# A recurrent block with two layer norms on one core: the two pre-activation products in strips of 64 columns, and another order of the fillers

## The chip, the core and the metric

The kernel runs on one core of a Trainium2 chip. The time is the device time of one execution in microseconds, from the runs of the kernel; a profiled execution gives the trace. TensorE (PE in the rows; PEld is its weight load) does the matmuls, ScalarE (ACT) the tanhs, VectorE (DVE) the norms and the products by element, GpSimd (POOL) one copy per block, and SyncE (SP) issues DMA transfers.

## The reference

For x of 8 sequences, 512 steps and 128 features, a recurrence runs over the steps, and its states are mixed into x; a layer norm follows, then a gated network of 384 hidden units, and a second layer norm:

```
u = x Wi' + bi;  sp = x Ws' + bs
state = tanh(state A' + u_t B') + sp_t;  y_t = state C'      (512 steps, one after the other)
x = layernorm(x + y Wo' + bo)
x = layernorm(x + (silu(x wg') * (x wu')) wd')               (weights are integers / 127)
```

All in f32.

## The kernel before

The 512 steps are cut into 32 blocks of 16; a block has 16 x 8 = 128 columns (8 sequences to a step), so everything that is not the recurrence works on 128 x 128 tiles, and one tile stands for one block.

With h = tanh(...) the recurrence becomes: the pre-activation of step t is A h of step t-1 plus terms of x alone: (B Wi) x of step t, (A Ws) x of step t-1, and a bias. The terms of x are made for a whole block ahead of time, in one of two PSUM banks (`pre`, even and odd blocks), by `pre_x` (L226), `pre_prev_x` (L230) and `pre_bias` (L234). `pre_prev_x` reads x eight columns (one step) further left than `pre_x`. One step of the recurrence is `chain_step` (L219): it waits for the tanh of the step before (`h_ready`), adds A h for 8 columns to its place in the bank, and releases ScalarE's next tanh (`chain_tanh`, L180), which releases the next `chain_step`.

Nearly all matmuls go through `by_columns` (L212): the 128 columns of the weights are cut in two strips of 64 (`WIDE`), each a matmul of its own to its own 64 partitions of the output, written 128*64 in the rows. A matmul of f32 is two passes, so a strip product is four matmuls and four weight loads in the trace. `pre_x` and `pre_prev_x` are single matmuls over all 128 columns (128*128 in the rows), two passes each, and so are the products of the start (L324 to L334) and some of block 0 (L348 to L361) which fold weights together.

TensorE's order is written out by hand: `period` (L286) holds the 16 steps of block k. After each `chain_step` stands a filler, `keep_warm`: a bf16 strip product of zeros whose result nobody reads, of 448 columns (512 in step 7, 224 in step 8). Behind the filler stands one product of other work: the mix of the states of block k-1 (step 0), the three pre-activation products of block k+1 (steps 1 to 3), for block k-2 the residual and the three down products (steps 4 to 7), for block k-1 the transpose of the normalised tile (step 8, with the bias of the next mix), the three gate products (9 to 11) and the three up products (12 to 14), and for block k the product of x into the mix (15). Block 0 is written out apart (L337 to L364).

VectorE works off, in program order for each block: the first norm (`norm1`, 11 operations, after `mix_ready`), the copy of the transpose (`copy_x1T`, which the gates wait for), the second norm of the block before (`norm2`), and the hidden product (`hidden`, L473), which waits for the three gate tanhs that ScalarE does after its tanhs of steps 12 to 14. GpSimd copies x of block k to one of two halves of `x_blk` (`copy_x`, L157), once `x_blk_used` says that the product of x of block k-2 is through; `mix_x` (L244) reads that copy as its weights and waits for it (`x_blk_ready`). SyncE stores one output tile per block. After the last step the tail (L377 on) runs the last block's mix, norms and network without overlap.

Of the kernel before, what the change touches and what calls it, by code (L numbers as in the profile page):

```python
# [25 lines left out]
BATCH, SEQ, D, HIDDEN = 8, 512, 128, 384  # L26
STEPS = 16
BLK = STEPS * BATCH
NBLK = SEQ // STEPS
HT = HIDDEN // D  # L30
# [7 lines left out]
WARM = 448  # L38
# [3 lines left out]
def post_ln_recurrent_block(nc, x_t, w_chain, w_out, bo_row, w_gate_up, w_down, out):  # L42
# [5 lines left out]
    with ctx:  # L48
        def sb(name, shape, dt=fp32):
            return ctx.enter_context(nc.sbuf_tensor(name, shape, dt))  # L50
# [21 lines left out]
        WoC_T = sb("WoC_T", [D, D])  # L72
# [4 lines left out]
        warm = sb("warm", [128, 512], mybir.dt.bfloat16)  # L77
        ones = sb("ones", [128, BLK])
        ident = sb("ident", [128, 128])
        x_blk = sb("x_blk", [D, 2, BLK])  # L80
        h = sb("h", [D, 2, BLK])
        x1 = sb("x1", [BLK, 2, D])
        x1_T = sb("x1_T", [D, BLK])
# [65 lines left out]
        @block.gpsimd  # L149
        def _(pool):  # L150
            nc.gpsimd.memset(ones[:], 1.0).then_inc(consts_ready, 1)
            pool.wait_ge(consts_ready, 1)
            nc.gpsimd.affine_select(out=ident[:], in_=ones[:], compare_op=ALU.is_equal, fill=0.0,
                                    base=0, pattern=[[-1, 128]],
                                    channel_multiplier=1).then_inc(consts_ready, 1)

            def copy_x(k, parity, first=False):  # L157

                if not first:
                    pool.wait_ge(x_blk_used, k - 1)  # L160
                nc.gpsimd.tensor_copy(x_blk[:, parity, :],  # L161
                                      x_sb[:, bass.ds(k * BLK, BLK)]).then_inc(x_blk_ready, 1)

            pool.wait_ge(x_loaded[0], 16)
            copy_x(0, 0, first=True)
            copy_x(1, 1, first=True)
            pool.wait_ge(x_loaded[1], 16)
            with nc.gpsimd.Fori(1, NBLK // 2) as j:
                copy_x(j * 2, 0)
                copy_x(j * 2 + 1, 1)  # L170


        @block.scalar
        def _(act):
            a, b = X_CHUNKS[0]
            act.dma_start(x_sb[:, a:b], x_t[:, a:b]).then_inc(x_loaded[0], 16)
            act.dma_start(wgu_int[:], w_gate_up[:, :]).then_inc(ffn_loaded, 16)
            act.dma_start(wd_int[:], w_down[:, :]).then_inc(ffn_loaded, 16)

            def chain_tanh(k, i, parity):  # L180
                act.wait_ge(z_ready, k * STEPS + i + 1)
                nc.scalar.activation(h[:, parity, i * BATCH:(i + 1) * BATCH],  # L182
                                     pre[parity][:, i * BATCH:(i + 1) * BATCH],
                                     TANH).then_inc(h_ready, 1)

            def gate_tanh(k, j, gate_ps=gate_ps, tile=0):
                act.wait_ge(gate_ready, k + 1 + tile)
                nc.scalar.activation(th[:, j, :], gate_ps[:, j * BLK:(j + 1) * BLK], TANH,  # L188
                                     scale=0.5).then_inc(th_ready, 1)

            def period(k, parity, ffn=True):
                for i in range(STEPS):
                    chain_tanh(k, i, parity)
                    if ffn and 12 <= i < 12 + HT:
                        gate_tanh(k - 1, i - 12)

            period(0, 0, ffn=False)
            period(1, 1)
            with nc.scalar.Fori(1, NBLK // 2 - 1) as j:
                period(j * 2, 0)  # L200
                period(j * 2 + 1, 1)
            period(LAST - 1, 0)
            period(LAST, 1)
            for j in range(HT):
                gate_tanh(LAST, j, gate_ps=last_gate[j], tile=j)
# [3 lines left out]
        def _(pe):  # L209
            mm = nc.tensor.matmul  # L210

            def by_columns(out, weights, moving, start, stop):  # L212

                for c in range(0, D, WIDE):
                    last = mm(out[c:c + WIDE], weights[:, c:c + WIDE], moving, start=start, stop=stop,  # L215
                              skip_group_check=True)
                return last
# [6 lines left out]
                by_columns(pre[parity][:, at:at + BATCH], A_T, rhs, start=False, stop=True).then_inc(z_ready, 1)  # L224

            def pre_x(k, parity):  # L226
                mm(pre[parity][:, 0:BLK], BWi_T, x_sb[:, bass.ds(k * BLK, BLK)],  # L227
                   start=True, stop=False, skip_group_check=True)

            def pre_prev_x(k, parity):  # L230
                mm(pre[parity][:, 0:BLK], AWs_T, x_sb[:, bass.ds(k * BLK - BATCH, BLK)],  # L231
                   start=False, stop=False, skip_group_check=True)

            def pre_bias(parity):  # L234
                by_columns(pre[parity][:, 0:BLK], ident[:], z_wide[:], start=False, stop=True)
# [6 lines left out]
                by_columns(mix_ps[:, 0:D], ident[:], out_rows[:], start=True, stop=False)  # L242

            def mix_x(k, parity):  # L244

                pe.wait_ge(x_blk_ready, k + 1)
                by_columns(mix_ps[:, 0:D], x_blk[:, parity, :], mix_x_T[:], start=False,
                           stop=False).then_inc(x_blk_used, 1)

            def mix_h(parity):  # L250
# [35 lines left out]
            def period(k, parity, ffn_down=2, nxt=True):  # L286


                for i in range(STEPS):
                    chain_step(k, i, parity)  # L290
                    keep_warm(512 if i == 7 else WARM // 2 if i == 8 else WARM)
                    if not ffn_down and 4 <= i < 8:
                        keep_warm(192)
                    if i == 0:
                        mix_h(1 - parity)
                    if i == 1 and nxt:
                        pre_x(k + 1, 1 - parity)
                    if i == 2 and nxt:
                        pre_prev_x(k + 1, 1 - parity)
                    if i == 3 and nxt:  # L300
                        pre_bias(1 - parity)
                    if i == 4 and ffn_down:
                        residual(k - 2, first=(ffn_down == 1))
                    if 5 <= i < 5 + HT and ffn_down:
                        down(k - 2, i - 5)
                    if i == 8:
                        transpose_x1(k - 1, 1 - parity)
                        mix_bias()
                    if 9 <= i < 9 + HT:
                        gate(k - 1, i - 9)  # L310
                    if 12 <= i < 12 + HT:
                        up(i - 12)
                    if i == STEPS - 1:
                        mix_x(k, parity)


            pe.wait_ge(warm_ready, 1)
            for _ in range(6):
# [2 lines left out]


            pe.wait_ge(wc_loaded, 16)
            mm(gate_ps[:, 0:D], Wi, B_T, start=True, stop=True).then_inc(products, 1)  # L324
            mm(up_ps[:, 0:D], Ws, A_T, start=True, stop=True).then_inc(products, 1)
            pe.wait_ge(wide_ready, 2)
            mm(pre[0][:, 0:BLK], B_T, bi_wide[:], start=True, stop=False, skip_group_check=True)
            mm(pre[0][:, BATCH:BLK], A_T, bs_wide[:, 0:BLK - BATCH], start=False, stop=False,
               skip_group_check=True)
            pe.wait_ge(folded, 1)  # L330
            pe.wait_ge(x_loaded[0], 16)
            mm(pre[0][:, 0:BLK], BWi_T, x_sb[:, 0:BLK], start=False, stop=False, skip_group_check=True)
            pe.wait_ge(folded, 2)
            mm(pre[0][:, BATCH:BLK], AWs_T, x_sb[:, 0:BLK - BATCH], start=False, stop=True,  # L334
               skip_group_check=True).then_inc(z_ready, 1)

            for i in range(1, STEPS):  # L337
                chain_step(0, i, 0)
                keep_warm(WARM // 2 if i in (11, 15) else WARM)
                if i in (6, 7, 10, 12, 13, 14):  # L340
                    keep_warm(192)
                if i == 1:
                    pre_x(1, 1)
                if i == 2:
                    pre_prev_x(1, 1)
                if i == 3:
                    pe.wait_ge(consts_ready, 2)
                    mm(mix_ps[:, 0:BLK], A_T, bs_wide[:], start=True, stop=False)  # L348
                if i == 4:
                    mm(mix_ps[:, 0:BLK], B_T, bi_wide[:], start=False, stop=True).then_inc(products, 1)  # L350
                if i == 5:
                    pe.wait_ge(wo_loaded, 32)
                    mm(gate_ps[:, 0:D], C, Wo_T, start=True, stop=True).then_inc(products, 1)
                if i == 8:
                    pe.wait_ge(folded, 3)
                    pre_bias(1)
                if i == 9:
                    pe.wait_ge(folded, 4)
                    mm(up_ps[:, 0:D], Ws, WoC_T[:], start=True, stop=True).then_inc(products, 1)
                if i == 11:  # L360
                    mm(down_ps[:, 0:D], bs_wide[:], WoC_T[:], start=True, stop=True).then_inc(products, 1)  # L361
            pe.wait_ge(folded, 6)
            mix_bias()
            mix_x(0, 0)  # L364
# [251 lines left out]
```

## Time and profile before

| | |
|---|---|
| Time, median of 3 runs | 331.11 us (331.07 to 336.0) |
| Profiled execution | 331.4 us, span of its instructions 329.7 us |
| TensorE busy | 322.9 us (98%), fillers included; weight loads 239.0 us |
| VectorE busy | 193.8 us (59%) |
| ScalarE busy | 108.6 us (33%) |
| GpSimd busy | 10.1 us (3%) |
| Issue to landing of the large load of x (1920 KB) | 10.0 us |

A busy TensorE says little here, since fillers count as busy; how far two tanhs of the recurrence are apart says how long a step takes. In a row of the trace, "[0.39 <-PE pre_odd L215]" means that the engine stood idle for 0.39 us before the instruction, and that a matmul to `pre_odd` ended that wait. L215 is the line in `by_columns` that all strip products have.

### The profile page before, as it was taken

Reading aid. Unit: us, or ns where it says so; the run is one execution under the profiler, and the core shown is the slowest. Engines: PE = TensorE matmul, PEld = TensorE weight load, DVE = VectorE, ACT = ScalarE, POOL = GpSimd, SP = SyncE. Lnnn points to the kernel's source line nnn. Section 1 sums busy time; section 2 is a strip of 40 time slices with the busy share of each in tenths; the row PEclk is TensorE's granted clock in tenths of the full one; section 3 lists DMA queues with packets and bytes.
Section 4 is the critical chain, followed back from the end, with each engine's and each line's share of the span. In section 5 each row is a group of like instructions: output and inputs, shape, how many; then the busy total and the mean of one; then the engine's idle time right before and its main releaser. Section 6 shows DMA issues by size and latency. Waiting matters only on the chain.

```text
span 329.7 us, 13899 instructions
## 1 busy us (share of the span) xinstructions
PE 322.9 (98%) x5184; PEld 239.0 (72%) x5184; DVE 193.8 (59%) x815; ACT 108.6 (33%) x609; POOL 10.1 (3%) x38
## 2 busy tenths in 40 slices
PE   8999999999999999999999999999999999999993
PEld 5567777777777777777777777777777777777672
DVE  1234665565676556567556557655656755555675
ACT  2223333333333332333333333333333333333320
POOL 1000000000000000000000000000000000000000
PEclk9999999999999999999999999999999999999999
DMA  6300000000000000000000000000000000000000
GB/s 222 162 2 2 12 10 10 9 1 8 8 8 8 8 0 8 8 8 8 8 8 0 8 8 8 8 8 0 8 8 8 8 8 8 0 8 10 10 11 16
DMA packets 5629, 5.43 MB, mean 16 GB/s; under 512 B 624, under 2 KB 5232, under 8 KB 5488
## 3 DMA queue, kind: packets, MB, share of 16 engines
q1 hardware_dynamic: 5184, 4.53, 4.2%
q10 hardware_dynamic: 432, 0.72, 0.6%
q8 instruction: 10, 0.16, 0.2%
q14 instruction: 3, 0.02, 0.0%
HBM read 3.15 MB, written 2.10 MB: 16 GB/s over the span
## 4 chain that ended last, share of the span: by engine, by line
PE 96%; DVE 2%; DMA 1%; issue 0%; ACT 0%; DVEq 0%
PE warm_ps L215 32%; PE pre_even L215 12%; PE pre_odd L215 12%; PE down_ps L215 8%; PE gate_ps L215 7%; PE mix_ps L215 6%; PE up_ps L215 6%; PE x1T_ps L215 2%; PE pre_odd L227 2%; PE pre_odd L231 2%; PE pre_even L231 2%; PE pre_even L227 2%; DMA wc<-w_chain 1%; DVE rs L437 0%; ACT h L182 0%
## 5 line engine op out<-in xcount | busy, mean ns | idle before, releaser
L215 PE MATMUL warm_ps<-warm 128*64 128x448 bf16 (+4 forms) x1078 | 189.9, 353 | 1.3 <-DVE warm L504 1.3
L182 ACT ACTIVATE h<-pre_even 128x8 f32<-128x8 f32 x256 | 45.5, 178 | 106.2 <-PE pre_even L215 103.2
L182 ACT ACTIVATE h<-pre_odd 128x8 f32<-128x8 f32 x256 | 45.5, 178 | 101.4 <-PE pre_odd L215 101.4
L215 PE MATMUL pre_odd<-h,wc 128*64 128x8 f32 x1024 | 72.1, 209 | 0.2
L215 PE MATMUL pre_even<-h,wc 128*64 128x8 f32 x1020 | 71.9, 210 | 0.3 <-ACT h L182 0.3
L215 PEld LDWEIGHTS pre_even<-h,wc 128*64 128x64 f32 x1020 | 52.0, 135 | 22.3 <-ACT h L182 2.3
L215 PEld LDWEIGHTS pre_odd<-h,wc 128*64 128x64 f32 x1024 | 52.3, 135 | 21.9 <-ACT h L182 2.2
L215 PEld LDWEIGHTS warm_ps<-warm 128*64 128x64 bf16 x1078 | 63.3, 113 | 2.8 <-DVE warm L504 1.3
L468 DVE COPY x_T<-x1T_ps 128x128 f32<-128x128 f32 x32 | 9.3, 292 | 69.2 <-PE x1T_ps L215 69.2
L437 DVE SCALAR_TENSOR_TENSOR rs<-rs 128x1 f32<-128x1 f32 x192 | 42.1, 219 | 6.8
L215 PE MATMUL gate_ps<-x_T,wgu 128*64 128x128 f32 x376 | 38.1, 281 | 0.0
L215 PE MATMUL down_ps<-wd,hid 128*64 128x128 f32 x384 | 36.7, 273 | 0.0
L215 PE MATMUL up_ps<-x_T,wgu 128*64 128x128 f32 x376 | 36.5, 273 | 0.0
L444 DVE SCALAR_TENSOR_TENSOR rs<-rs 128x1 f32<-128x1 f32 x192 | 30.5, 159 | 6.5
L215 PEld LDWEIGHTS down_ps<-wd,hid 128*64 128x64 f32 x384 | 27.4, 138 | 5.2
L215 PEld LDWEIGHTS up_ps<-x_T,wgu 128*64 128x64 f32 x376 | 27.2, 138 | 4.3
L215 PEld LDWEIGHTS gate_ps<-x_T,wgu 128*64 128x64 f32 x376 | 24.4, 137 | 8.0 <-DVE x_T L468 5.1
L475 DVE SCALAR_TENSOR_TENSOR gt<-th,gate_ps 128x384 f32<-128x384 f32 x31 | 17.2, 555 | 20.9 <-ACT th L188 20.9
L188 ACT ACTIVATE th<-gate_ps 128x128 f32<-128x128 f32 x94 | 25.5, 272 | 0.0
L161 POOL COPY x_blk<-x_sb 128x128 f32 (+1 forms) x32 | 9.4, 296 | 288.8 <-PE mix_ps L215 285.9
L479 DVE TENSOR_TENSOR hid<-gt,up_ps 128x384 f32<-128x384 f32 x31 | 17.2, 555 | 1.1
L420 DVE BATCH_NORM_AGGREGATE mv<-stats 128x2 f32<-128x6 f32 x64 | 11.6, 182 | 6.0
(84 smaller groups left out, 260.8 us busy)
## 6 DMA issues: line engine op xcount, KB each, us to landing
out<-y SPq DMA_DIRECT2D x32, 64.0 KB, 1.5
x_sb<-x_t SPq DMA_DIRECT2D x1, 1920.0 KB, 10.0
wgu_int<-w_gate_up ACTq DMA_DIRECT2D x1, 384.0 KB, 4.3
wc<-w_chain SPq DMA_DIRECT2D x1, 257.0 KB, 3.2
wd_int<-w_down ACTq DMA_DIRECT2D x1, 192.0 KB, 6.0
x_sb<-x_t ACTq DMA_DIRECT2D x1, 128.0 KB, 3.4
wo<-w_out SPq DMA_DIRECT2D x1, 128.0 KB, 3.7
bo_rows<-bo_row SPq DMA_DIRECT2D x1, 64.0 KB, 5.9
```

The source lines that it names most:

```text
L161: nc.gpsimd.tensor_copy(x_blk[:, parity, :], x_sb[:, bass.ds(k * BLK, BLK)]).then_inc(x_blk_ready, 1)
L182: nc.scalar.activation(h[:, parity, i * BATCH:(i + 1) * BATCH], pre[parity][:, i * BATCH:(i + 1) * BATCH], TANH).then_inc(h_ready, 1)
L188: nc.scalar.activation(th[:, j, :], gate_ps[:, j * BLK:(j + 1) * BLK], TANH, scale=0.5).then_inc(th_ready, 1)
L215: last = mm(out[c:c + WIDE], weights[:, c:c + WIDE], moving, start=start, stop=stop, skip_group_check=True)
L227: mm(pre[parity][:, 0:BLK], BWi_T, x_sb[:, bass.ds(k * BLK, BLK)], start=True, stop=False, skip_group_check=True)
L231: mm(pre[parity][:, 0:BLK], AWs_T, x_sb[:, bass.ds(k * BLK - BATCH, BLK)], start=False, stop=False, skip_group_check=True)
L420: return signal(nc.vector.bn_aggr(mv[:, n, :], stats[:, n, :]))
L437: return signal(nc.vector.scalar_tensor_tensor(out=t, in0=r, scalar=nh, in1=r, op0=ALU.mult, op1=ALU.mult))
L444: return signal(nc.vector.scalar_tensor_tensor(out=r, in0=t, scalar=1.5, in1=r, op0=ALU.add, op1=ALU.mult))
L468: nc.vector.tensor_copy(x1_T[:], x1T_ps[:, 0:BLK]).then_inc(x1T_copied, 1)
L475: gated = signal(nc.vector.scalar_tensor_tensor(out=gt[:], in0=th[:], scalar=1.0, in1=tiles(gate_ps), op0=ALU.add, op1=ALU.mult))
L479: nc.vector.tensor_tensor(hid[:], gt[:], tiles(up_ps), ALU.mult).then_inc(hid_ready, 1)
```

## The change

`pre_x` and `pre_prev_x` go through `by_columns`, as do the products of the start and of block 0. They read x not from the large tile at an address that depends on k, but from GpSimd's copy, which gets eight more columns on the left: columns 8 to 135 are the block, columns 0 to 127 the block one step earlier. So `pre_x` is now the one that waits for the copy, in the block before the one that the copy belongs to. `mix_x` moves from step 15 to step 9, the gates from steps 9 to 11 to steps 10 to 12, the ups from 12 to 14 to 13 to 15, and ScalarE's gate tanhs from steps 12 to 14 to 13 to 15. The filler of step 8 goes, that of step 7 has 448 columns like the others.

```diff
-        x_blk = sb("x_blk", [D, 2, BLK])
+        x_blk = sb("x_blk", [D, 2, BATCH + BLK])
...
                 nc.gpsimd.tensor_copy(x_blk[:, parity, :],
-                                      x_sb[:, bass.ds(k * BLK, BLK)]).then_inc(x_blk_ready, 1)
+                                      x_sb[:, bass.ds(k * BLK - BATCH, BATCH + BLK)]).then_inc(x_blk_ready, 1)
...
-            copy_x(0, 0, first=True)
+            nc.gpsimd.tensor_copy(x_blk[:, 0, BATCH:BATCH + BLK], x_sb[:, 0:BLK]).then_inc(x_blk_ready, 1)
...
-                    if ffn and 12 <= i < 12 + HT:
-                        gate_tanh(k - 1, i - 12)
+                    if ffn and 13 <= i < 13 + HT:
+                        gate_tanh(k - 1, i - 13)
...
             def pre_x(k, parity):
-                mm(pre[parity][:, 0:BLK], BWi_T, x_sb[:, bass.ds(k * BLK, BLK)],
-                   start=True, stop=False, skip_group_check=True)
+                pe.wait_ge(x_blk_ready, k + 1)
+                by_columns(pre[parity][:, 0:BLK], BWi_T, x_blk[:, parity, BATCH:BATCH + BLK],
+                           start=True, stop=False)
 
             def pre_prev_x(k, parity):
-                mm(pre[parity][:, 0:BLK], AWs_T, x_sb[:, bass.ds(k * BLK - BATCH, BLK)],
-                   start=False, stop=False, skip_group_check=True)
+                by_columns(pre[parity][:, 0:BLK], AWs_T, x_blk[:, parity, 0:BLK],
+                           start=False, stop=False)
...
             def mix_x(k, parity):
-
-                pe.wait_ge(x_blk_ready, k + 1)
-                by_columns(mix_ps[:, 0:D], x_blk[:, parity, :], mix_x_T[:], start=False,
+                by_columns(mix_ps[:, 0:D], x_blk[:, parity, BATCH:BATCH + BLK], mix_x_T[:], start=False,
                            stop=False).then_inc(x_blk_used, 1)
...
                     chain_step(k, i, parity)
-                    keep_warm(512 if i == 7 else WARM // 2 if i == 8 else WARM)
+                    if i != 8:
+                        keep_warm(WARM)
...
-                    if 9 <= i < 9 + HT:
-                        gate(k - 1, i - 9)
-                    if 12 <= i < 12 + HT:
-                        up(i - 12)
-                    if i == STEPS - 1:
+                    if i == 9:
                         mix_x(k, parity)
+                    if 10 <= i < 10 + HT:
+                        gate(k - 1, i - 10)
+                    if 13 <= i < 13 + HT:
+                        up(i - 13)
...
-            mm(gate_ps[:, 0:D], Wi, B_T, start=True, stop=True).then_inc(products, 1)
+            by_columns(gate_ps[:, 0:D], Wi, B_T, start=True, stop=True).then_inc(products, 1)
...
```

The last two lines stand for eleven products of the start and of block 0 that change in the same way (L324 to L334 and L348 to L361).

## Rows read from the trace of the kernel before

**Rows 1.** The page, part 4: shares of the chain of waits by engine.

```profile
PE 96%; DVE 2%; DMA 1%; issue 0%; ACT 0%; DVEq 0%
```

**Rows 2.** Timeline of ScalarE, mid kernel: start us, duration us, instruction, count, idle before.

```profile
150.11 0.18 ACT L182 ACTIVATE h<-pre_even 128x8 f32<-128x8 f32 x1 [0.44 <-PE pre_even L215]
...
153.50 0.18 ACT L182 ACTIVATE h<-pre_odd 128x8 f32<-128x8 f32 x1 [0.39 <-PE pre_odd L215]
154.06 0.18 ACT L182 ACTIVATE h<-pre_odd 128x8 f32<-128x8 f32 x1 [0.39 <-PE pre_odd L215]
154.91 0.18 ACT L182 ACTIVATE h<-pre_odd 128x8 f32<-128x8 f32 x1 [0.67 <-PE pre_odd L215]
155.76 0.18 ACT L182 ACTIVATE h<-pre_odd 128x8 f32<-128x8 f32 x1 [0.67 <-PE pre_odd L215]
...
158.59 0.18 ACT L182 ACTIVATE h<-pre_odd 128x8 f32<-128x8 f32 x1 [0.39 <-PE pre_odd L215]
159.21 0.18 ACT L182 ACTIVATE h<-pre_odd 128x8 f32<-128x8 f32 x1 [0.45 <-PE pre_odd L215]
159.82 0.18 ACT L182 ACTIVATE h<-pre_odd 128x8 f32<-128x8 f32 x1 [0.44 <-PE pre_odd L215]
```

**Rows 3.** Timeline of all engines, step 1 of the same block: TensorE.

```profile
154.16 0.30 PEld L227 LDWEIGHTS pre_even<-x_sb,prev_x_T 128*128 128x128 f32 x2 [0.20 <-issue]
...
154.57 0.29 PE L215 MATMUL pre_odd<-h,wc 128*64 128x8 f32 x4
```

**Rows 4.** Timeline of all engines, steps 8 and 9 of the same block: TensorE.

```profile
158.39 0.27 PE L215 MATMUL warm_ps<-warm 128*64 128x224 bf16 x2
...
158.49 0.39 PE L215 MATMUL x1T_ps<-ident,x 128*64 128x128 f32 x4
...
158.92 0.24 PE L215 MATMUL pre_odd<-h,wc 128*64 128x8 f32 x4
...
159.27 0.20 PEld L215 LDWEIGHTS gate_ps<-x_T,wgu 128*64 128x64 f32 x4 [0.17 <-DVE x_T L468]
```

**Rows 5.** Timeline of GpSimd: the copy of block 2.

```profile
17.53 0.29 POOL L161 COPY x_blk<-x_sb 128x128 f32 x1 [12.76 <-PE mix_ps L215]
```

**Rows 6.** Timeline of ScalarE in block 0 and the first step of block 1.

```profile
7.02 0.18 ACT L182 ACTIVATE h<-pre_even 128x8 f32<-128x8 f32 x1 [0.39 <-PE pre_even L215]
...
11.26 0.18 ACT L182 ACTIVATE h<-pre_even 128x8 f32<-128x8 f32 x1 [0.67 <-PE pre_even L215]
...
13.81 0.18 ACT L182 ACTIVATE h<-pre_even 128x8 f32<-128x8 f32 x1 [0.67 <-PE pre_even L215]
...
15.13 0.18 ACT L182 ACTIVATE h<-pre_even 128x8 f32<-128x8 f32 x1 [0.58 <-PE pre_even L215]
...
17.47 0.18 ACT L182 ACTIVATE h<-pre_odd 128x8 f32<-128x8 f32 x1 [0.47 <-PE pre_odd L215]
```

**Rows 7.** Timeline of VectorE, mid kernel: the hidden product, the first norm's end.

```profile
153.33 0.55 DVE L479 TENSOR_TENSOR hid<-gt,up_ps 128x384 f32<-128x384 f32 x1
...
156.27 0.41 DVE L450 TENSOR_SCALAR x<-mix_ps,mv,rs 128x128 f32<-128x128 f32 x1
```

**Rows 8.** Timeline of VectorE in block 0: the end of the dequantisation.

```profile
15.57 0.35 DVE L526 TENSOR_SCALAR wd<-wd_int 128x384 f32<-128x384 int32 x1
```

**Rows 9.** Timeline of SyncE: the issue of the large load of x.

```profile
2.20 0.43 SPq L137 DMA_DIRECT2D x_sb<-x_t  x1
```

**Rows 10.** Timeline of TensorE at the start: six fillers, the first two products.

```profile
1.27 2.69 PE L215 MATMUL warm_ps<-warm 128*64 128x496 bf16 x12 [1.27 <-DVE warm L504]
4.04 0.80 PE L324 MATMUL gate_ps<-wc 128*128 128x128 f32 x2
4.63 0.63 PE L325 MATMUL up_ps<-wc 128*128 128x128 f32 x2
```

**Rows 11.** Timeline of VectorE at the end: the last hidden product of the body.

```profile
317.95 0.56 DVE L479 TENSOR_TENSOR hid<-gt,up_ps 128x384 f32<-128x384 f32 x1
```

**Rows 12.** Busy time by engine in a stretch; granted clock (PEclk), DMA last.

```profile
60.00:120.00 60.00, 60.00 (x996) 45.22 (x996) 35.84 (x150) 20.62 (x117) 1.77 (x6) 1.00 0.02 7
```

More of the change, by code:

```diff
@@ L323, in _ @@
             pe.wait_ge(wc_loaded, 16)
-            mm(gate_ps[:, 0:D], Wi, B_T, start=True, stop=True).then_inc(products, 1)
-            mm(up_ps[:, 0:D], Ws, A_T, start=True, stop=True).then_inc(products, 1)
+            by_columns(gate_ps[:, 0:D], Wi, B_T, start=True, stop=True).then_inc(products, 1)
+            by_columns(up_ps[:, 0:D], Ws, A_T, start=True, stop=True).then_inc(products, 1)
             pe.wait_ge(wide_ready, 2)
-            mm(pre[0][:, 0:BLK], B_T, bi_wide[:], start=True, stop=False, skip_group_check=True)
-            mm(pre[0][:, BATCH:BLK], A_T, bs_wide[:, 0:BLK - BATCH], start=False, stop=False,
-               skip_group_check=True)
+            by_columns(pre[0][:, 0:BLK], B_T, bi_wide[:], start=True, stop=False)
+            by_columns(pre[0][:, BATCH:BLK], A_T, bs_wide[:, 0:BLK - BATCH], start=False, stop=False)
             pe.wait_ge(folded, 1)
             pe.wait_ge(x_loaded[0], 16)
-            mm(pre[0][:, 0:BLK], BWi_T, x_sb[:, 0:BLK], start=False, stop=False, skip_group_check=True)
+            by_columns(pre[0][:, 0:BLK], BWi_T, x_sb[:, 0:BLK], start=False, stop=False)
             pe.wait_ge(folded, 2)
-            mm(pre[0][:, BATCH:BLK], AWs_T, x_sb[:, 0:BLK - BATCH], start=False, stop=True,
-               skip_group_check=True).then_inc(z_ready, 1)
+            by_columns(pre[0][:, BATCH:BLK], AWs_T, x_sb[:, 0:BLK - BATCH], start=False, stop=True).then_inc(z_ready, 1)
             for i in range(1, STEPS):
@@ L347, in _ @@
                     pe.wait_ge(consts_ready, 2)
-                    mm(mix_ps[:, 0:BLK], A_T, bs_wide[:], start=True, stop=False)
+                    by_columns(mix_ps[:, 0:BLK], A_T, bs_wide[:], start=True, stop=False)
                 if i == 4:
-                    mm(mix_ps[:, 0:BLK], B_T, bi_wide[:], start=False, stop=True).then_inc(products, 1)
+                    by_columns(mix_ps[:, 0:BLK], B_T, bi_wide[:], start=False, stop=True).then_inc(products, 1)
                 if i == 5:
                     pe.wait_ge(wo_loaded, 32)
-                    mm(gate_ps[:, 0:D], C, Wo_T, start=True, stop=True).then_inc(products, 1)
+                    by_columns(gate_ps[:, 0:D], C, Wo_T, start=True, stop=True).then_inc(products, 1)
                 if i == 8:
@@ L358, in _ @@
                     pe.wait_ge(folded, 4)
-                    mm(up_ps[:, 0:D], Ws, WoC_T[:], start=True, stop=True).then_inc(products, 1)
+                    by_columns(up_ps[:, 0:D], Ws, WoC_T[:], start=True, stop=True).then_inc(products, 1)
                 if i == 11:
-                    mm(down_ps[:, 0:D], bs_wide[:], WoC_T[:], start=True, stop=True).then_inc(products, 1)
+                    by_columns(down_ps[:, 0:D], bs_wide[:], WoC_T[:], start=True, stop=True).then_inc(products, 1)
             pe.wait_ge(folded, 6)
```

## The prediction

> **What bounds the kernel now.** I read the chain of waits first: TensorE holds 96% of it [rows 1]. That doesn't say that its work is the limit, because the fillers are sized to fill every gap. So the next view is ScalarE's order of time: each of the 512 recurrence steps has one tanh of 8 columns, and the distance of two of them is the price of a step. Six plain steps take 153.50 - 150.11 = 3.39 us, 0.565 each [rows 2], whichever strip product of 128 columns (gate, up, hidden mixing) stands in them. This is the loop itself (four small matmuls, tanh, back); a step cannot be shorter, only longer. Four steps of a block are longer [rows 2]: the two that follow the pre-activation products (154.06 to 154.91 to 155.76: 0.85 each), the one with the transpose (158.59 to 159.21: 0.62) and the first gate's (159.21 to 159.82: 0.61). Everything that the change can give in the body is there: 2 x 0.285 + 0.055 + 0.045 = 0.67 us of 9.71 per block.
>
> Then TensorE's own order of time in the long steps. The pre-activation product is the only one in 128-column form there. Its weight load starts after 0.20 us in which nothing holds TensorE that the profile shows, and from its start to the next recurrence matmul it takes 154.57 - 154.16 = 0.41 us [rows 3]. Two strip products, transpose and bias, take 158.92 - 158.49 = 0.43 us together [rows 4], 0.22 each: their loads run under the work before them. 0.20 of waiting and 0.41 - 0.22 = 0.19 of longer work make 0.39, of which some 0.1 filled slack; 0.285 is left in the step.
>
> **Part 1, strips for the two products, 30 blocks.** Removed: two 128-column products, each two passes. Added: two strip products, each four matmuls and four loads. Each of these steps then has what a plain step has: recurrence, filler of 448 columns, one strip product. I price it at 0.565, so 2 x 0.285 = 0.57 per block are gained.
> The product now waits for GpSimd's copy. From block 2 on that copy is started by the mix product of x, which moves from step 15 to step 9: more than seven steps before it is wanted. Eight more columns lengthen a copy by 8/128 of 0.29 us, 0.02. The first use is the tight one: the third copy ran at 17.53 for 0.29 us [rows 5], right after the mix product of block 0; with 0.02 more it will end 0.37 after the first tanh of block 1 (17.47, [rows 6]), and the loads of that step's strip product are due about 0.4 after it, behind its filler's start. That can cost 0 to 0.1 us, once; I take 0, nearest to the moment when the loads start. What waits behind it on TensorE's queue is the next recurrence step. Register arithmetic for x's address leaves TensorE's queue; priced at 0.
>
> **Part 2, the filler order.** Step 8 loses its filler of 224 columns: 158.49 - 158.39 = 0.10 us [rows 4]. Without it, 0.62 would be 0.52, so the step falls to the floor of 0.565: 0.055 gained. The load of the transpose is then not hidden by a filler; even half of the 0.10 given back leaves it at 0.57. Step 7's filler shrinks from 512 to 448 columns: nothing, its step was at the floor already.
> The first gate's step waited 0.17 us for VectorE's copy of the transpose, at the load of 159.27 [rows 4]. The gates start a step later, and the mix product of x, which waits for nothing there, takes the place: 0.61 falls to 0.565, 0.045 gained.
> What is late next: the transpose waits for VectorE's first normalisation, and everything on VectorE moves. Gate tanhs, gating and the hidden product (153.33, 0.55 us, [rows 7]) come one step later, so the hidden product ends not 0.38 (153.88 against 153.50) but 0.95 after the next block's first tanh. From its end to x1 VectorE needs 156.27 + 0.41 - 153.88 = 2.80 us [rows 7], so x1 is there at +3.75. The transpose can start where the filler starts now, 0.20 before the tanh of step 8 (158.39 against 158.59), which moves to +8 x 0.565 = 4.52: at +4.32. Some 0.55 us of cover are left of today's 158.39 - 156.68 = 1.7; I price it at 0. Down products and the second normalisation have more.
>
> **Part 3, block 0.** Five steps in a row take 11.26 - 7.02 = 4.24 instead of 2.825 [rows 6]: 1.415. The ones that end at 13.81 and 15.13 follow idle times of 0.67 and 0.58 against 0.39 of a plain step (as the row at 7.02 has): 0.28 and 0.19. Sum 1.885. Cover: the dequantisation ends at 15.57 + 0.35 = 15.92 [rows 8] and block 1 wants it somewhat ahead of its tanh at 17.47; it hangs on the bias product of step 11, so it comes 1.7 us earlier too. The large load of x is issued at 2.20 [rows 9] and takes 10.0 us; block 1 will want it at about 15.3, 3 us after it has landed.
>
> **Part 4, start and end.** The start's six products become strips. The first takes 0.80 us after the strip fillers, the second 0.63 [rows 10]; I take their difference, 0.17, as what the change of form costs there. Ends: nothing, and 0.75, if two of them fell from about 0.6 to the 0.22 of a strip product; a loss is excluded because strips of fillers already overlap at that early pace. At the end VectorE does the last hidden product of the body (317.95, [rows 11]) one step later, and the last normalisation stands behind it on the same queue: +0.565. Ends: 0 and 0.57; I take 0.565, since the hidden product ends after the last mix product.
>
> **Sum.** 30 x 0.67 = 20.1; the last block, which has no next products, 0.10; block 0 1.885; start 0.17; end -0.565: 21.7 us. The profiled execution took 331.4 us (span 329.7), so 309.7; the median of the runs is 0.3 lower, so **309.4 us**.
>
> **A rule that speaks against it.** The granted clock reads 1.00, the level of 2.4 GHz, in the body [rows 12], with TensorE busy throughout. Fillers go from 14 x 448 + 512 + 224 = 7008 columns in 9.71 us to 15 x 448 = 6720 in 9.04 us, so 722 per us become 743. In the sum the clock stays. The Trainium skill, "TensorE: Matmul & The Clock Gate" (section "Part 4: PE-mode transpose"), says that transposes don't count as busy work for the clock in the way other matmuls do; step 8 would then be a step without a filler in which little counts. By that rule the time would be that of the slower rival below. The trace has the transpose as an ordinary matmul against the identity, behind a filler of only 224 columns, at granted clock 1.00.
>
> **Rivals.**
> - *Steps 8 and 9 don't fall.* The exposed load of the transpose, or a late copy, eats 0.10 per block: 309.4 + 31 x 0.10 = 312.5 us. For it: without the filler nothing hides that load. Against: 0.045 of room in step 8, and a whole step in step 9. 8%.
> - *VectorE becomes the bound.* If the cover of 0.55 isn't there and the transpose stands, the loop stands with it: 0.3 late per block gives 309.4 + 30 x 0.3 = 318.4 us. For: the cover falls by two thirds. Against: each term above has its row. 4%.
> - *The strips don't take the delay away*, because it belongs to something else in these products (the address from a register, the large tile of x). Then only the fillers' part comes: 31 x 0.10 - 0.565 = 2.5 us, 328.6. Against: products of block 0 with fixed addresses and other tiles show the same 0.28. 3%.
> - *Slower: the clock falls* to 1.2 GHz in the part of the block where step 8 has no filler. The early fillers show the price: six of 496 columns take 2.69 us [rows 10], 0.41 to 0.45 each, where 224 columns take 0.10 later, 0.22 for 496 [rows 4]. At half pace, filler and product alone take 0.38 + 0.43 = 0.81, and the step with the recurrence about 1.0, 0.44 more. 50 such steps of 512 eat the gain; 64 make it 2% slower; eight in each of 30 blocks cost 105 and give 415 us. Against: more filler columns per us than now. 3%.
>
> **Numbers.** Forecast 82%, rivals 8, 4, 3 and 3%. Low end: end of kernel unchanged (-0.57) and start at its best (-0.58): 308.2. High end: the first rival, 312.6. 2% is 6.6 us, about what can be told from no change here. Faster 0.94 (forecast and the first two rivals), same 0.035, slower 0.025.
>
> **What would show it.** Right: tanh distances of 0.565 in all sixteen steps, a block of 9.04 us, loads of the pre-activation products under the filler, no wait of the transpose on VectorE, each block's hidden product starting 0.40 after the next block's first tanh instead of 0.17 before it. Wrong: steps 1 and 2 still at 0.85 (third rival), step 8 over 0.58 with its load exposed (first) or ended by VectorE (second), fillers of 448 columns longer than 0.36 (fourth).

## The result, and the profile after

The changed kernel takes 309.75 us (median of three runs, 309.56 to 309.84) against 331.11 before; the ratio is 0.932, with a 95% interval of 0.9215 to 0.9424. The forecast was 309.4, in a range of 308.2 to 312.6. The profiled execution took 309.56 us, its span 307.9: 21.8 us less than the span before, where the sum had 21.7. Executions of one kernel differ by up to 8 us (331.07 to 339.64 for the kernel before, over all sets of runs), and the ratios leave out only the slowest of them.

| | before | after |
|---|---|---|
| Span of the profiled execution | 329.7 us | 307.9 us |
| TensorE busy | 322.9 us (98%) | 300.5 us (98%) |
| VectorE busy | 193.8 us (59%) | 191.1 us (62%) |

TensorE's share of busy time is the same, 98%, with 21.8 us gone: the share said nothing about the limit. The order of time of ScalarE does. In the rows that follow (timeline of ScalarE, one block of the kernel after; start, duration, instruction, idle before and who ended it) stand the tanhs of steps 0 to 3 of a block (the pre-activation products stand in steps 1 and 2), those of steps 8 to 10, and the first tanh of the next block.

```profile
151.00 0.18 ACT L182 ACTIVATE h<-pre_even 128x8 f32<-128x8 f32 x1 [0.22 <-PE pre_even L215]
151.56 0.18 ACT L182 ACTIVATE h<-pre_even 128x8 f32<-128x8 f32 x1 [0.39 <-PE pre_even L215]
152.13 0.18 ACT L182 ACTIVATE h<-pre_even 128x8 f32<-128x8 f32 x1 [0.39 <-PE pre_even L215]
152.69 0.18 ACT L182 ACTIVATE h<-pre_even 128x8 f32<-128x8 f32 x1 [0.39 <-PE pre_even L215]
...
155.52 0.18 ACT L182 ACTIVATE h<-pre_even 128x8 f32<-128x8 f32 x1 [0.39 <-PE pre_even L215]
156.09 0.18 ACT L182 ACTIVATE h<-pre_even 128x8 f32<-128x8 f32 x1 [0.39 <-PE pre_even L215]
156.65 0.18 ACT L182 ACTIVATE h<-pre_even 128x8 f32<-128x8 f32 x1 [0.39 <-PE pre_even L215]
...
160.04 0.18 ACT L182 ACTIVATE h<-pre_odd 128x8 f32<-128x8 f32 x1 [0.22 <-PE pre_odd L215]
```

Against [rows 2]: 0.85, 0.85, 0.62 and 0.61 have all become 0.56 or 0.57, and the block takes 160.04 - 151.00 = 9.04 us, sixteen steps of 0.565. Each tanh has the same 0.39 of idle time before it (0.22 where a gate tanh stands in it), which is the loop's own.

The next rows are TensorE in steps 1, 8 and 9 of the same block (timeline of all engines), and answer to [rows 3, 4].

```profile
151.37 0.36 PE L215 MATMUL warm_ps<-warm 128*64 128x448 bf16 x2
151.37 0.34 PEld L215 LDWEIGHTS pre_odd<-x_blk,prev_x_T 128*64 128x64 f32 x4
...
151.56 0.39 PE L215 MATMUL pre_odd<-x_blk,prev_x_T 128*64 128x128 f32 x4
...
151.79 0.29 PE L215 MATMUL pre_even<-h,wc 128*64 128x8 f32 x4
...
155.29 0.20 PEld L215 LDWEIGHTS x1T_ps<-ident,x 128*64 128x64 f32 x4
155.32 0.42 PE L215 MATMUL x1T_ps<-ident,x 128*64 128x128 f32 x4
...
155.57 0.39 PE L215 MATMUL mix_ps<-out_rows,ident 128*64 128x128 f32 x4
...
155.79 0.25 PE L215 MATMUL pre_even<-h,wc 128*64 128x8 f32 x4
```

The filler of step 1 before, with which the load of 154.16 in [rows 3] has to be compared, is this (timeline of TensorE):

```profile
153.86 0.36 PE L215 MATMUL warm_ps<-warm 128*64 128x448 bf16 x2
```

So before, the load of the pre-activation product started, together with the product, 154.16 - 153.86 = 0.30 us after the filler's matmuls had begun; after, it starts with these (151.37), and the product itself 0.19 later (151.56). From there to the recurrence's matmul it takes 151.79 - 151.56 = 0.23 us instead of 0.41. These two differences, 0.11 and 0.18, are the 0.285 of a step, within rounding. In step 8 the transpose's load stands exposed, as the first rival had it, but it costs little: transpose and bias take 155.79 - 155.32 = 0.47 instead of 0.43, which the step has room for.

VectorE, timeline of the same block, for [rows 7]: hidden product, start and end of the first normalisation. Its last row is the copy that follows the transpose, with the time for which VectorE waited for it.

```profile
151.40 0.55 DVE L477 TENSOR_TENSOR hid<-gt,up_ps 128x384 f32<-128x384 f32 x1
151.87 0.29 DVE L412 BATCH_NORM_STATS2 stats<-mix_ps 128x6 f32<-128x128 f32 x1
...
154.21 0.41 DVE L448 TENSOR_SCALAR x<-mix_ps,mv,rs 128x128 f32<-128x128 f32 x1
...
155.79 0.29 DVE L466 COPY x_T<-x1T_ps 128x128 f32<-128x128 f32 x1 [1.17 <-PE x1T_ps L215]
```

The hidden product starts 0.40 after the block's first tanh (before: 0.17 ahead of it), and x1 is there at 154.62, 0.70 us before the transpose starts at 155.32. The normalisation's first operation starts 0.47 after the hidden product does. Before, it started at 153.93, 0.60 after the hidden product (153.33, [rows 7]) and right behind a mix product on TensorE (timeline of all engines, before):

```profile
153.49 0.39 PE L215 MATMUL mix_ps<-WoC_T,h 128*64 128x128 f32 x4
...
153.93 0.30 DVE L414 BATCH_NORM_STATS2 stats<-mix_ps 128x6 f32<-128x128 f32 x1
```

### The profile page after: what moved, and what is told of

Its sections match the earlier page's. It is cut to its first block, busy times and chain, and to the rows that moved or that the text cites. A ratio compares the mean times of both kernels' runs of the same rounds, so it can differ in the third digit from the quotient of the medians.

```text
span 307.9 us, 14041 instructions
## 1 busy us (share of the span) xinstructions
PE 300.5 (98%) x5268; PEld 228.9 (74%) x5268; DVE 191.1 (62%) x815; ACT 108.6 (35%) x609; POOL 10.3 (3%) x38
## 4 chain that ended last, share of the span: by engine, by line
PE 95%; DVE 2%; DMA 1%; issue 0%; ACT 0%; DVEq 0%
PE warm_ps L215 33%; PE pre_even L215 15%; PE pre_odd L215 15%; PE down_ps L215 9%; PE gate_ps L215 7%; PE mix_ps L215 7%; PE up_ps L215 7%; PE x1T_ps L215 3%; DMA wc<-w_chain 1%; DVE rs L435 0%; ACT h L182 0%; DVE rs L442 0%; DVE stats L412 0%; DVE gt L473 0%; DVE mv L418 0%
## 5 line engine op out<-in xcount | busy, mean ns | idle before, releaser
L215 PE MATMUL warm_ps<-warm 128*64 128x448 bf16 (+3 forms) x1016 | 180.7, 357 | 1.3 <-DVE warm L502 1.3
L215 PE MATMUL pre_odd<-h,wc 128*64 128x8 f32 x1024 | 73.2, 212 | 0.2
L215 PE MATMUL pre_even<-h,wc 128*64 128x8 f32 x1020 | 73.0, 212 | 0.3 <-ACT h L182 0.3
L215 PEld LDWEIGHTS pre_odd<-h,wc 128*64 128x64 f32 x1024 | 50.6, 134 | 23.2 <-ACT h L182 2.2
L215 PEld LDWEIGHTS pre_even<-h,wc 128*64 128x64 f32 x1020 | 50.4, 134 | 23.5 <-ACT h L182 2.5
L215 PEld LDWEIGHTS warm_ps<-warm 128*64 128x64 bf16 x1016 | 59.6, 113 | 2.8 <-DVE warm L502 1.3
L215 PE MATMUL gate_ps<-x_T,wgu 128*64 128x128 f32 x376 | 36.5, 273 | 0.0
L215 PEld LDWEIGHTS gate_ps<-x_T,wgu 128*64 128x64 f32 x376 | 27.3, 138 | 4.3
L161 POOL COPY x_blk<-x_sb 128x136 f32 (+1 forms) x31 | 9.4, 303 | 260.7 <-PE mix_ps L215 260.7
```

The costliest lines, as they stand in the source:

```text
L161: nc.gpsimd.tensor_copy(x_blk[:, parity, :], x_sb[:, bass.ds(k * BLK - BATCH, BATCH + BLK)]).then_inc(x_blk_ready, 1)
```

## The experiments

### Each half of the change alone

**Strips only**: the kernel before, with the two products read from the copy in strips, the copy with its eight more columns as in the change, and nothing else.

```diff
 def pre_x(k, parity):
-    mm(pre[parity][:, 0:BLK], BWi_T, x_sb[:, bass.ds(k * BLK, BLK)], ...)
+    pe.wait_ge(x_blk_ready, k + 1)
+    by_columns(pre[parity][:, 0:BLK], BWi_T, x_blk[:, parity, BATCH:BATCH + BLK], ...)
 def pre_prev_x(k, parity):
-    mm(pre[parity][:, 0:BLK], AWs_T, x_sb[:, bass.ds(k * BLK - BATCH, BLK)], ...)
+    by_columns(pre[parity][:, 0:BLK], AWs_T, x_blk[:, parity, 0:BLK], ...)
...
```

> The kernel before with the two pre-activation products alone in strips from the copy; fillers, gates, mix product of x (step 15), start and block 0's folding products as before. Theory (the 128-column form costs 0.285 us in each of two steps): 31 blocks x 0.57 = 17.6 us less, 313.5 us; steps 1 and 2 at 0.565, steps 8 and 9 still 0.62 and 0.61, the tail as before. Rival (with the mix product in step 15 the copy comes too late for step 1 of the next block): up to 0.1 us more per block, 313.5 to 316.5, with step 1 over 0.57. Rival (the delay belongs to something else): 331.

Measured: 314.24 us (313.84 at best), ratio 0.9491 (0.9455 to 0.9527). ScalarE's timeline from the first tanh of a block on:

```profile
150.17 0.18 ACT L182 ACTIVATE h<-pre_odd 128x8 f32<-128x8 f32 x1 [0.39 <-PE pre_odd L215]
150.74 0.18 ACT L182 ACTIVATE h<-pre_odd 128x8 f32<-128x8 f32 x1 [0.39 <-PE pre_odd L215]
151.30 0.18 ACT L182 ACTIVATE h<-pre_odd 128x8 f32<-128x8 f32 x1 [0.39 <-PE pre_odd L215]
151.87 0.18 ACT L182 ACTIVATE h<-pre_odd 128x8 f32<-128x8 f32 x1 [0.39 <-PE pre_odd L215]
...
154.69 0.18 ACT L182 ACTIVATE h<-pre_odd 128x8 f32<-128x8 f32 x1 [0.39 <-PE pre_odd L215]
155.32 0.18 ACT L182 ACTIVATE h<-pre_odd 128x8 f32<-128x8 f32 x1 [0.45 <-PE pre_odd L215]
155.93 0.18 ACT L182 ACTIVATE h<-pre_odd 128x8 f32<-128x8 f32 x1 [0.44 <-PE pre_odd L215]
```

Steps 1 and 2 are at the floor, steps 8 and 9 still take 0.63 and 0.61. So the strips alone give the 0.57 per block, and a copy that starts only at the end of the block before comes in time: moving the mix product forward was not needed for that.

**Order only**: the kernel before with the new places of gates, ups, tanhs, mix product and fillers.

```diff
-keep_warm(512 if i == 7 else WARM // 2 if i == 8 else WARM)
+if i != 8:
+    keep_warm(WARM)
...
+if i == 9: mix_x(k, parity)
-if 9 <= i < 9 + HT: gate(k - 1, i - 9)
+if 10 <= i < 10 + HT: gate(k - 1, i - 10)
...
```

The lines not shown move the mix product out of step 15, and the ups and the gate tanhs from steps 12 to 14 to steps 13 to 15.

> The kernel before with the order of the filler, mix product, gates, ups and gate tanhs of the change alone; both products stay 128 columns wide. Theory: steps 8 and 9 fall to 0.565 (31 x 0.10 = 3.1 us less), the end is 0.565 longer: 328.5 us. Rival (the transpose's load is exposed, or a copy late): the steps stay, 331.7.

Measured: 329.14 us (328.34 at best), ratio 0.9926 (0.9903 to 0.9948). A gain of under 1%. In its trace a block takes 9.61 us instead of 9.71: steps 8 and 9 are at 0.565, steps 1 and 2 still at 0.85, and the last normalisation starts 1.44 us after the last tanh, where it started 0.87 after it before. So the gain is that of steps 8 and 9, less the longer end. In the body the two halves add up: 0.57 and 0.10 make the 0.67 by which a block got shorter (9.71 to 9.04). The times leave a remainder: 0.9491 and 0.9926 make 0.942, and the whole change has 0.932, some 3.3 us more. Some 1.5 us of it are strips that only the whole change has, 1.885 - 0.57 = 1.3 in the other products of block 0 and about 0.2 at the start. The remaining 1.8 us are not explained; they lie within the interval of the whole change (0.9215 to 0.9424).

### What the 128-column form costs, and where

**128 columns from the copy**: the changed kernel with `mm(...)` over all 128 columns in both products, at the copy's fixed addresses.

```diff
-by_columns(pre[parity][:, 0:BLK], BWi_T, x_blk[:, parity, BATCH:BATCH + BLK], ...)
+mm(pre[parity][:, 0:BLK], BWi_T, x_blk[:, parity, BATCH:BATCH + BLK], ...)
...
```

> The changed kernel with the two products back in 128-column form, but read from GpSimd's copy at fixed addresses. Theory (the form costs it): 309.75 + 31 x 0.57 = 327.4 us, steps 1 and 2 at 0.85. Rival (the register address or the large tile cost it): 309.8, steps at 0.565.

Measured: 327.91 us, ratio 0.9891 (0.9869 to 0.9914); 327.4 was expected. ScalarE's timeline, the tanhs of steps 1 to 3:

```profile
152.01 0.18 ACT L182 ACTIVATE h<-pre_odd 128x8 f32<-128x8 f32 x1 [0.39 <-PE pre_odd L215]
152.86 0.18 ACT L182 ACTIVATE h<-pre_odd 128x8 f32<-128x8 f32 x1 [0.67 <-PE pre_odd L215]
153.71 0.18 ACT L182 ACTIVATE h<-pre_odd 128x8 f32<-128x8 f32 x1 [0.67 <-PE pre_odd L215]
```

Steps 1 and 2 are at 0.85 again. The register address and the large tile are out; the form is what costs.

**Both products in one step**: as that kernel, with both in step 2.

```diff
-if i == 1 and nxt: pre_x(k + 1, 1 - parity)
-if i == 2 and nxt: pre_prev_x(k + 1, 1 - parity)
+if i == 2 and nxt:
+    pre_x(k + 1, 1 - parity)
+    pre_prev_x(k + 1, 1 - parity)
...
```

> As the kernel with 128-column products from the copy, but both products stand in step 2, one behind the other. Theory (the cost is paid at the change between the strip form and the 128-column form, so once for both): step 1 falls to 0.565, step 2 takes 0.85 and one more product of two passes, 0.21, so 1.06; 1.63 in place of 1.70 per block, 325.2 us. Rival (each 128-column product costs its 0.285 by itself): step 2 at 1.13, 327.4 as before.

Measured: 325.74 us (325.09 at best), ratio 0.9846 (0.9746 to 0.9945). The trace decides more finely than the time; step 2 in the timeline of all engines, filler, both products and the next recurrence matmul, with the tanhs on either side:

```profile
151.47 0.36 PE L215 MATMUL warm_ps<-warm 128*64 128x448 bf16 x2
151.66 0.18 ACT L182 ACTIVATE h<-pre_odd 128x8 f32<-128x8 f32 x1 [0.39 <-PE pre_odd L215]
151.76 0.30 PEld L228 LDWEIGHTS pre_even<-x_blk,prev_x_T 128*128 128x128 f32 x2 [0.20 <-issue]
...
151.97 0.30 PEld L232 LDWEIGHTS pre_even<-x_blk,prev_x_T 128*128 128x128 f32 x2
...
152.08 0.39 PE L232 MATMUL pre_even<-x_blk,prev_x_T 128*128 128x128 f32 x2
...
152.40 0.29 PE L215 MATMUL pre_odd<-h,wc 128*64 128x8 f32 x4
...
152.74 0.18 ACT L182 ACTIVATE h<-pre_odd 128x8 f32<-128x8 f32 x1 [0.90 <-PE pre_odd L215]
```

The first product starts with the 0.20 of waiting; the second has none, its loads run beside the first one's matmuls (151.97 against 151.76). The step takes 152.74 - 151.66 = 1.08; 1.06 was expected of a cost per change of form, 1.13 of a cost per product. The second product lengthens the step from 0.85 to 1.08, by 0.23, which is what a strip product takes as well (151.56 to 151.79 in the rows of the profile after). So the cost is paid once, on the way from strips to 128 columns: a later start, and a load that nothing hides. The 0.20 of waiting are not its size, since the filler's matmuls run meanwhile, from 151.47 to about 151.83. The Trainium skill, "TensorEngine Tiling (Array Packing)" (section "Key Properties"), says that a change of tiling mode drains TensorE; these rows fit it, since the first load starts 151.76 - 151.47 = 0.29 us after the filler's matmuls have begun, near their end, and the second does not wait. Where the fillers ran at half the pace (last section), the same wait is 0.39 us. Little is saved by standing side by side: a block takes 9.55 us instead of 9.61, since the second product now comes on top of a full step.

### Whether the floor is a floor

**Half the filler** and **no filler** in the blocks from 1 on:

```diff
-        keep_warm(WARM)
+        keep_warm(WARM // 2)      # half;  left out altogether in the other kernel
```

> The changed kernel with fillers of 224 columns in place of 448 in the blocks from 1 on. Theory (a step is the loop of matmul, tanh and back, 0.565, and the fillers only fill its gaps): 309.75 us, all steps at 0.565, granted clock 1.00. Rival (the clock falls when the fillers shrink): steps of about 0.69, as those with fillers and no product in block 0 of the strips-only kernel while its clock was low; up to 0.125 x 496 = 62 us more, 372.

> The changed kernel without any filler in the blocks from 1 on, so that TensorE has the recurrence and one strip product per step, some 0.36 of 0.565 us. If the clock stays: 309.75 us, since a step is the loop's own length and no filler is on it. If the clock falls (the fourth rival's condition): steps of 0.65 to 0.75, so 0.085 to 0.185 x 496 = 42 to 92 us more, 352 to 402.

Half the filler: 310.04 us (309.32 to 310.64), ratio 0.926 (0.9173 to 0.9347), the same as the changed kernel beside it (310.53, 0.9304). From block 1 on every step is at 0.565, as the first tanhs of two blocks, sixteen steps apart, show:

```profile
151.97 0.18 ACT L182 ACTIVATE h<-pre_even 128x8 f32<-128x8 f32 x1 [0.22 <-PE pre_even L215]
...
161.02 0.18 ACT L182 ACTIVATE h<-pre_odd 128x8 f32<-128x8 f32 x1 [0.22 <-PE pre_odd L215]
```

So the floor is the loop, and the fillers are on nobody's path. Without fillers: between 310.73 and 318.88 us in four executions. Of the profiled one, at 310.73, stretches of the span with busy times by engine, then granted clock, DMA share and GB/s, and ScalarE's steps in the second stretch.

```profile
10.00:288.00 278.00, 272.57 (x4052) 160.99 (x4048) 176.10 (x746) 102.45 (x582) 9.08 (x30) 1.00 0.03 9
288.10:294.80 6.70, 6.42 (x78) 5.14 (x76) 4.06 (x21) 1.78 (x10) 0.00 (x0) 0.50 0.00 0
```

```profile
291.50 0.18 ACT L182 ACTIVATE h<-pre_odd 128x8 f32<-128x8 f32 x1 [0.49 <-PE pre_odd L215]
292.57 0.18 ACT L182 ACTIVATE h<-pre_odd 128x8 f32<-128x8 f32 x1 [0.89 <-PE pre_odd L215]
293.24 0.18 ACT L182 ACTIVATE h<-pre_odd 128x8 f32<-128x8 f32 x1 [0.49 <-PE pre_odd L215]
```

From block 2 up to 288 us the clock stays at 2.4 GHz and the steps at 0.565 (all but one, of 0.62) without a single filler; block 1 keeps four of 192 columns in steps 4 to 7, where it has no down products. Then it falls to 1.2 for 6.8 us, in the last block, where three steps have no product either: a step takes 0.67 and step 8, two products, 1.07. My "42 to 92 us more" was far too much: the one fall cost 1.3 us. The slower executions were not profiled, but their mean granted clocks were lower: 0.978 at 313.03 us and 0.924 at 318.80 and 318.88, against 0.988 in the profiled one and 0.995 or more in every execution of the other kernels. As an estimate, a mean of 0.924 over a span of 317.1 us is 2 x 0.076 x 317.1 = 48 us at half clock, against 6.8 in the profiled execution. Where these stretches lay, and whether nothing else was slower, is not shown. So the fillers could be halved without a loss, but not left out: two of four executions then took 8 us more than the changed kernel beside them.

### VectorE's cover

One and three more operations of VectorE ahead of the first normalisation, from block 4 on:

```diff
...
+for e in range(1):        # 3 in the other kernel
+    nc.vector.tensor_tensor(extra[:, e, :], wd[:], wd[:], ALU.mult)
 norm1(k - 1, 1 - parity)
```

> The changed kernel with one more operation of VectorE per block from block 4 on (a product of 128 x 384 elements into a scratch tile), ahead of the first normalisation. In the changed kernel's trace the first normalisation ends at 154.62 and the transpose can start at about 155.32, so 0.70 us are free. Theory: an operation of some 0.55 us stays under that, 309.75 us, all steps at 0.565. Rival (less is free than the rows say, as in the second rival): 28 x the part that doesn't fit.

> As the one before with three such operations, d us each by their rows: 3 d - 0.70 us per block don't fit, in 28 blocks. With d between 0.42 and 0.55 that is 16 to 27 us more, 325 to 336; step 8 alone is longer, and the transpose's load waits for VectorE. Rival (VectorE isn't near to a bound): 309.75.

One more: 311.35 us (309.79 to 312.33), ratio 0.9373 (0.929 to 0.9455), and all blocks from 1 to 30 at 9.04 or 9.05 but two: block 5 has 9.09, and block 6 9.24, where VectorE's added operation started 0.33 us late for no reason that the profile shows. Three more: 331.86 us (331.07 at best), ratio 1.0001 (0.996 to 1.0043); the whole gain is gone. Its step 8 in the timeline of all engines:

```profile
166.90 0.18 ACT L183 ACTIVATE h<-pre_even 128x8 f32<-128x8 f32 x1 [0.39 <-PE pre_even L216]
166.99 0.41 DVE L449 TENSOR_SCALAR x<-mix_ps,mv,rs 128x128 f32<-128x128 f32 x1
167.46 0.20 PEld L216 LDWEIGHTS x1T_ps<-ident,x 128*64 128x64 f32 x4 [0.69 <-DVE x L449]
...
168.23 0.18 ACT L183 ACTIVATE h<-pre_even 128x8 f32<-128x8 f32 x1 [1.15 <-PE pre_even L216]
```

The transpose waits 0.69 us for x1, and TensorE's order lets no recurrence step pass it: the step takes 1.33, 0.765 over the floor. Rows of the same trace have the three operations start at 163.25 and the normalisation at 164.66, so 1.41 us were added and 1.41 - 0.765 = 0.65 of them were free: the cover. VectorE, 62% busy in the changed kernel, is 0.65 us per block away from being the bound.

### The ends

The changed kernel with the last block's gates, ups and tanhs a step earlier, and without the filler in the last step of block 0.

```diff
...
-            period(LAST, 1, nxt=False)
+            period(LAST, 1, nxt=False, at=9)      # gates from step 9, ups from 12, mix_x in step 15
...
-                keep_warm(WARM // 2 if i in (11, 15) else WARM)
+                if i < STEPS - 1:
+                    keep_warm(WARM // 2 if i == 11 else WARM)
```

> The changed kernel with two edits at its ends: in the last block the gates, ups and gate tanhs stand one step earlier (steps 9, 12, 12) and the mix product in step 15, as before the change; in block 0 the last step has no filler. Theory (the last hidden product, one step late, holds VectorE's last normalisation): the end is 0.565 us shorter, less 0.05 for the gate that waits again for the transpose's copy; and the first step of block 1 falls from 0.65 to 0.57. In all 0.6 us less than the changed kernel: 309.15. Rival (the last mix product holds the end, not the hidden product): 0.05 to 0.1 less, 309.7.

> The changed kernel as it is, on the same chip as the kernels beside it: 309.75 us.

Measured: 309.98 us, ratio 0.9268 (0.9203 to 0.9332), and for the changed kernel beside it 310.53, ratio 0.9304 (0.923 to 0.9378). The intervals overlap, so by time alone the two are the same; the traces show what moved. VectorE at the end of the changed kernel, and then of this one:

```profile
296.11 0.55 DVE L477 TENSOR_TENSOR hid<-gt,up_ps 128x384 f32<-128x384 f32 x1
296.58 0.29 DVE L412 BATCH_NORM_STATS2 stats<-mix_ps 128x6 f32<-128x128 f32 x1
```

```profile
295.68 0.55 DVE L478 TENSOR_TENSOR hid<-gt,up_ps 128x384 f32<-128x384 f32 x1
296.15 0.29 DVE L413 BATCH_NORM_STATS2 stats<-mix_ps 128x6 f32<-128x128 f32 x1
```

The last tanh of the recurrence starts at 295.14 in the first and 295.28 in the second. So the last normalisation starts 1.44 us after it, and 0.87 with the edit: 0.57 back, less 0.04 for the one gate that waits again. The other edit gave nothing; the step up to the first tanh of block 1 stays at 0.64 with the filler gone, so the filler didn't hold it. The trace has two strip products there, the mix's bias and its product of x, from 14.49 to the recurrence's matmul at 15.01; that they hold it was not tested. The span of this trace is half a microsecond shorter than that of the changed kernel (307.4 against 307.9), with the first tanh at the same time (6.21 and 6.19).

## Why the prediction was right

- **What bounds it.** A step is the loop, 0.565, and only four steps of a block were longer. Shown: all sixteen at 0.565 after, and unchanged by half the filler.
- **Part 1, 0.57 per block for the strips.** Shown by the strips-only kernel, and from the other side by the 128-column form put back. That the cost is the change of form was argued from block 0; the kernel with both products in one step shows it. The split of the 0.285 was loose: during the 0.20 in which nothing was seen to hold TensorE, the filler's matmuls ran, and a strip product too starts 0.19 after the filler; the form costs 0.11 there and 0.18 in the product. GpSimd's copy cost nothing even at its tight first use: the step of block 1 that waits for it takes 0.565.
- **Part 2, 0.055 and 0.045 for steps 8 and 9.** Right, and apart from the strips in the order-only kernel. The first rival's mechanism, an exposed load, is there (0.47 instead of 0.43 for the two products) and stays under the step's room. VectorE's cover was put at 0.55 and is 0.65 to 0.70, since x1 comes 154.62 - 151.00 = 3.62 after the block's first tanh and not 3.75. The 2.80 from the hidden product to x1 were read where the normalisation had to start 0.60 after the hidden product's start, right behind the mix product; now that one is through earlier, and it starts 0.47 after (151.40 and 151.87). That is the 0.13.
- **Part 3, block 0.** From the first tanh to block 1 it took 17.47 - 6.46 = 11.01 us and takes 15.32 - 6.19 = 9.13: 1.88, as in the sum.
- **Part 4.** The last normalisation starts 1.44 after the last tanh, where it was 0.87 before: 0.57 longer, as forecast, and the last experiment takes the 0.57 back by the cause that was named. The start's 0.17 is the weak term: the first tanh came 0.27 earlier (6.19 against 6.46), but in other profiled executions of kernels with the same start it came anywhere from 5.96 to 7.47. What of the 0.27 the strips gave can't be told from one execution.
- **The slower rival.** The clock stayed at 1.00 throughout the body, and its condition was far off: half the filler doesn't bring it down. By the Trainium skill's rule on transposes, cited in the prediction, the filler of step 8 would have mattered; these runs don't show that it does. The clock did fall in the kernel without any filler.
- **Size.** Sum 21.7, spans 21.8. The body measured 20.15 for the sum's 20.1 (from the first tanh of block 1 to that of the last block, 291.49 and 271.34); that the totals agree to 0.1 is in part luck, since the start came out 0.10 over its term and scatters by more than that from execution to execution. The 0.35 us between forecast and median come from taking the difference of the medians to the profiled execution as 0.3 again; after, the profiled execution was 0.2 under its median.

## What to carry to other kernels

When a loop carries a latency that no engine's busy time shows, take the distance between two turns of it as the unit, list which turns are longer than the shortest, and price a change by those alone; fillers and 98% busy engines then stop misleading. A matmul in another column form than its neighbours can cost more than its own passes, here 0.285 us in a step of 0.565, since its load did not run under the work before it: keep one form throughout. Putting the odd ones side by side paid the change once, but saved only 0.06 of 0.57 us per block here. Fillers that are on nobody's path can be cut down, but look at the clock of several executions before they go altogether. And when an order is tightened, look up what the next-late producer has left: here 0.65 us of 9.04.

## What the runs showed of the hardware that was not expected

TensorE's clock does not rise at the same time in each execution, and the granted clock of the profile doesn't show it: it reads 1.00 in a stretch for which the trace holds no clock event yet. The first event, a granted clock of 1.00, comes between 4.7 and 9.9 us in ten of the twelve traces, at 18.0 in that of the strips-only kernel and at 23.9 in that of the order-only kernel. In the profiled execution of the strips-only kernel the granted clock of the stretches from 1 to 22 us reads 1.00, but the tanhs of block 0 are these (timeline of ScalarE):

```profile
9.38 0.18 ACT L182 ACTIVATE h<-pre_even 128x8 f32<-128x8 f32 x1 [0.78 <-PE pre_even L215]
10.34 0.18 ACT L182 ACTIVATE h<-pre_even 128x8 f32<-128x8 f32 x1 [0.78 <-PE pre_even L215]
11.80 0.18 ACT L182 ACTIVATE h<-pre_even 128x8 f32<-128x8 f32 x1 [1.28 <-PE pre_even L215]
...
18.40 0.18 ACT L182 ACTIVATE h<-pre_even 128x8 f32<-128x8 f32 x1 [1.16 <-PE pre_even L215]
18.97 0.18 ACT L182 ACTIVATE h<-pre_even 128x8 f32<-128x8 f32 x1 [0.39 <-PE pre_even L215]
```

Steps with a strip product take 0.96 and those with a 128-column product 1.46, where they take 0.565 and 0.85 later; the rise falls in the step that ends at 18.40, where the first clock event is at 18.0. From 10 to 17 us TensorE was busy for 7.00 of 7.00 us, and yet the clock had not risen. That execution took 319.02 us, where the best one of the same kernel took 313.84. At that pace the 128-column form costs 1.46 - 0.96 = 0.50 us a step in place of 0.285.
